# Image 2's statistics ahead of the first convolution, two normalised chunks ahead of a deviation, and statistics' matmuls in column groups

## The diff under test

Three things are changed. On TensorE, `means(2)` and `variances(2)` stand ahead of the first convolution rather than behind it. On ScalarE, image 2's deviation stands behind chunks 8 and 9 of image 1's normalised chunks rather than ahead of them. Each matmul of `means` and `variances`, 128 rows by 128 columns by one element, is written as four of 32 columns each, for every image.

```diff
@@ block.scalar
             for t in range(ON_POOL, NORM_FIRST):
 
-                if t == NORM_FIRST - 2:
-                    deviation(FIRST - 2)
                 normalised_chunk(t).then_inc(second_xn_made, 1)
+            deviation(FIRST - 2)
             act.wait_ge(y_scale_made, 1)
@@ block.tensor
             def means(m):
                 pe.wait_ge(chan_stats_made, m + 1)
                 wait(pe, norm_ready, m)
-                nc.tensor.matmul(stat_ps[:, 2 * (m % 2):2 * (m % 2) + 1], group_mean, chan_stats[:, m % 2, 0:1],
-                                 start=True, stop=True).then_inc(group_mean_made, 1)
+                for j in range(TILES):
+                    own = slice(WIDE * j, WIDE * (j + 1))
+                    mm = nc.tensor.matmul(stat_ps[own, 2 * (m % 2):2 * (m % 2) + 1], group_mean[:, own],
+                                          chan_stats[:, m % 2, 0:1], start=True, stop=True)
+                mm.then_inc(group_mean_made, 1)
 
             def variances(m):
                 pe.wait_ge(spread_made, m + 1)
-                nc.tensor.matmul(stat_ps[:, 2 * (m % 2) + 1:2 * (m % 2) + 2], group_mean, spread[:, :],
-                                 start=True, stop=True).then_inc(group_var_made, 1)
+                for j in range(TILES):
+                    own = slice(WIDE * j, WIDE * (j + 1))
+                    mm = nc.tensor.matmul(stat_ps[own, 2 * (m % 2) + 1:2 * (m % 2) + 2], group_mean[:, own],
+                                          spread[:, :], start=True, stop=True)
+                mm.then_inc(group_var_made, 1)
...
             means(0)
             variances(0)
             warm_up()
-            means(1)
-            variances(1)
+            for m in (1, 2):
+                means(m)
+                variances(m)
             pe.wait_ge(weights_made, TILES)
             for t in range(T):
                 conv(t)
 
-                if t == 0:
-                    means(FIRST - 2)
-                    variances(FIRST - 2)
                 if t == 3:
```

## The computation

```python
def _gn(v, G=32, eps=1e-5):
    B_, C_, H_, W_ = v.shape
    g = v.reshape(B_, G, C_ // G, H_, W_)
    m = jnp.mean(g, axis=(2, 3, 4), keepdims=True)
    s = jnp.var(g, axis=(2, 3, 4), keepdims=True)
    return ((g - m) / jnp.sqrt(s + eps)).reshape(v.shape)

def conv(x, ...):                      # xc, xh, xv, xd1, xd2: slices of x by channel
    yc = _dwconv(xc, cen_tensor)
    yh = _dwconv(xh, dir_tensor[:, None, :])
    yv = _dwconv(xv, dir_tensor[:, :, None])
    yd1 = _dwconv(xd1, dir_tensor[:, :, None] * eye)
    yd2 = _dwconv(xd2, dir_tensor[:, :, None] * eye[:, ::-1])
    mix = lambda Wm, t: jnp.einsum('oc,bchw->bohw', Wm, t)
    out_cen = mix(cen2cen, yc) + mix(par2cen, yh + yv) + mix(dia2cen, yd1 + yd2)
    od_cen = mix(cen2dir, yc)
    out_dirs = [od_cen + mix(dir2dir, t) for t in (yh, yv, yd1, yd2)]
    return jnp.concatenate([out_cen] + out_dirs, axis=1)

return x + conv(_gn(x), ...)
```

## The kernel as it stood

| | |
|---|---|
| time before, median of 3 runs | 257.07 us (257.06 to 258.2) |
| profiled execution: its own time | 255.75 us |
| profiled execution: span of the slowest core | 253.9 us (cores: 247.5 to 253.9) |
| TensorE matmul busy | 214.8 us, 85% of the span |
| VectorE, ScalarE, GpSimd busy | 176.8, 161.0, 144.4 us |
| chain that ended last | TensorE 78%, DMA 6%, VectorE 6%, waits for nothing shown 4% |
| TensorE matmul busy, 32 to 48.17, 48.17 to 53.58, 90 to 200 us | 83%, 0%, 99% |

### Profiler output for the unedited kernel

How to read it: one execution, slowest core, us unless ns; L and a number is a source line. 1 busy time by engine, 2 the same in 40 slices (tenths; PEclk the granted TensorE clock), 3 DMA queues, 4 the chain that set the end, 5 groups by cost and what they waited for, 6 DMA issues and landing times.

```text
span 253.9 us, 9272 instructions; the slowest of 8 cores (247.5 to 253.9 us)
## 1 busy us (share of the span) xinstructions
PE 214.8 (85%) x3916; PEld 154.3 (61%) x3916; DVE 176.8 (70%) x414; ACT 161.0 (63%) x252; POOL 144.4 (57%) x185
## 2 busy tenths in 40 slices
PE   0261087559999899999999999999999999999994
PEld 0221044325767576767667777756676769997792
DVE  3699539937877686878777787877787655554554
ACT  8051526806878787878678787877878788743220
POOL 9378609462484939393847575757575757670000
PEclk9996579958999999999999999999999999999999
DMA  6996903988479899989897989897958484958045
GB/s 153 289 332 213 336 24 112 346 268 279 161 232 359 300 341 320 357 292 359 306 349 261 343 326 336 323 344 287 337 210 319 161 320 153 331 200 322 33 184 190
DMA packets 21496, 67.99 MB, mean 268 GB/s; under 512 B 6480, under 2 KB 7376, under 8 KB 21456
## 3 DMA queue, kind: packets, MB, share of 16 engines
q1 hardware_dynamic: 13776, 52.66, 57.9%
q0 software_dynamic: 7680, 14.75, 17.8%
HBM read 19.05 MB, written 18.87 MB: 149 GB/s over the span
## 4 chain that ended last, share of the span: by engine, by line
PE 78%; DMA 6%; DVE 6%; issue 4%; POOL 2%; ACT 2%; SPq 0%; DVEq 0%; POOLq 0%; ACTq 0%
PE y_ps L693 57%; PE out_ps L706 18%; DMA stacked<-split 4%; DMA images<-x 3%; PE stat_ps L715 2%; PE stat_ps L720 2%; DVE piece_stats L461 2%; ACT split L385 1%; POOL stacked L255 1%; DVE spread L475 1%; DVE y_sb L539 1%; DVE images L546 1%; POOL split L343 1%; DVE norm_scale L498 0%; SPq L280 0%
## 5 line engine op out<-in xcount | busy, mean ns | idle before, releaser
L693 PE MATMUL y_ps<-stacked,conv_w 128*32 128x480 f16 (+1 forms) x2880 | 167.6, 367 | 16.6 <-DMA stacked<-split 8.9
L693 PEld LDWEIGHTS y_ps<-stacked,conv_w 128*32 128x32 f16 x2880 | 106.3, 97 | 52.2 <-issue 21.2
L343 POOL TENSOR_TENSOR split<-xn_piece,split 128x480 f16<-128x480 f32 (+1 forms) x75 | 77.7, 1043 | 74.0 <-ACT split L385 65.3
L539 DVE SCALAR_TENSOR_TENSOR y_sb<-y_ps,y_scale,y_sb 128x480 f16<-128x480 f32 (+1 forms) x80 | 55.6, 696 | 57.6 <-ACT y_sb L400 57.6
L400 ACT ACTIVATE y_sb<-y_ps,y_scale 128x480 f16<-128x480 f32 (+1 forms) x80 | 51.4, 644 | 61.1 <-PE y_ps L693 61.1
L706 PE MATMUL out_ps<-y_sb,mix_w 128*32 128x480 f16 (+1 forms) x960 | 70.0, 361 | 0.1
L385 ACT ACTIVATE split<-images,norm_bias,norm_scale 128x480 f16<-128x480 f32 (+1 forms) x80 | 60.1, 760 | 2.6 <-DVE norm_bias L503 2.6
L379 ACT ACTIVATE xn_piece<-images,norm_bias,norm_scale 128x480 f32<-128x480 f32 (+1 forms) x73 | 55.4, 760 | 0.7 <-DMA stacked<-split 0.7
L255 POOL DMA_DIRECT2D stacked<-split x96 | 52.2, 546 | 2.5 <-PE y_ps L693 0.4
L461 DVE BATCH_NORM_STATS2 piece_stats<-images 128x6 f32<-128x480 f32 (+1 forms) x80 | 49.4, 629 | 4.3 <-DMA images<-x 4.3
L546 DVE SCALAR_TENSOR_TENSOR images<-out_ps,images 128x480 f32<-128x480 f32 (+1 forms) x80 | 50.1, 629 | 0.0
(11 more groups left out here) (41 smaller groups left out, 46.9 us busy)
## 6 DMA issues: line engine op xcount, KB each, us to landing
stacked<-split SPq DMA_DIRECT2D x48, 299.8 KB, 3.3
stacked<-split POOLq DMA_DIRECT2D x96, 149.9 KB, 5.2
images<-x SPq DMA_DIRECT2D x15, 720.0 KB, 9.6
out<-images SPq DMA_DIRECT2D x15, 720.0 KB, 7.3
images<-x SPq DMA_DIRECT2D x15, 432.0 KB, 8.3
out<-images SPq DMA_DIRECT2D x15, 432.0 KB, 4.4
images<-x SPq DMA_DIRECT2D x2, 480.0 KB, 5.4
out<-images SPq DMA_DIRECT2D x4, 240.0 KB, 2.1
```

The costliest lines, as they stand in the source:

```text
L343: nc.gpsimd.tensor_tensor(rows(split[:, m % NR, 1, :], at, ROWS[c]), xn(t).rearrange("p (r w) -> p r w", w=HW), rows(split[:, m % NR, 0, : ...
L539: nc.vector.scalar_tensor_tensor(y_sb[:, t % YS, 1, 0:n], y_ps[:, t % YR, 0:n], y_scale[:, 0:1], y_sb[:, t % YS, 0, 0:n], ALU.mult, ALU.su ...
L693: mm = nc.tensor.matmul(y_ps[WIDE * j:WIDE * (j + 1), t % YR, 0:ROWS[c] * HW], conv_w16[:, j, k, :], rows(stacked[:, m % ER, j, :], BASE + ...
```

## Timing with the edit

The edit saved 3.8% of the run time.

| | before | after |
|---|---|---|
| time, median of 4 runs each | 257.06 us (256.2 to 258.2) | 247.31 us (247.07 to 248.07) |
| ratio, with 95% interval | | 0.9615 (0.9568 to 0.9662) |
| profiled execution: time, span | 255.75, 253.9 us | 247.37, 245.6 us |

A forecast was written before the change was run, and what follows sets the result against it. The prediction took TensorE to set the pace once image 1 flows (over 99% busy from 90 to 200 us), after a 5.41 us pause. Sum: 257.1 - 7.5 (shift) - 1.5 (clock) = 248 us, between 244 and 252.5.

The forecast's parts named there:

- the order of the work: Before image 1's first convolution: GpSimd's copy issues start near 32 us, 7.5 us earlier, and copies land near 46, not 53.5.
- TensorE ready by 44 to 45 us: TensorE before image 1: with image 2's statistics out of the way, image 0's convolutions and mixes end near 44 to 45 us.
- 1.5 us saved by the clock: First convolution and mix behind the pause: a shorter pause keeps the clock up, together up to 2.5 us, 1.5 counted.
- The steady stream behind it is kept whole, so the end moves with it: TensorE behind image 1's first convolution: the stream stays unchanged, so the 7.5 us shift reaches the kernel's end.
- Column groups counted as nothing: Statistics steps on TensorE, 26 of about 0.32 us: groups could overlap neighbours or cost more; nothing counted.
- the way to 273 us: Statistics steps: each group costs a whole step, 26 x 0.95 us is 25 more, less 9 gained; slower: chance 0.05.
- the sum, 248: Whole kernel: 257.1 less 7.5 for the shift and 1.5 for the clock gives 248 us.
- The 9.0 us counted for the order and the clock: Around image 1's first convolution: 7.5 us from the earlier copies plus 1.5 us from the clock.

## Afterwards

### Why the prediction was right, and where it was not

**The main cause is the order of the work, and it was forecast.** The prediction said that image 1's first convolution waited for its shifted copies, that these hung on two normalised chunks which stood on ScalarE behind image 2's deviation, and that the deviation hung on statistics queued on TensorE behind the first convolution. With both moves in the order and the statistics' matmuls as wide as before the kernel took 248.14 us, beside 255.40 before and 247.04 for the whole change on the same chip: 7.3 of 8.4 us. The column groups alone left it between 253.8 and 257.5 us on a chip where before took 255.85. Each link is in the trace: GpSimd issued the copies from 31.05 us rather than 39.50, the last landed 7.7 us earlier in the mean of the eight cores (7.5 were forecast), and the pause before that convolution, 5.41 us on the slowest core, was gone on the slowest core after the change and fell from 3.5 to 1.0 us in the mean of the eight.

**TensorE ready by 44 to 45 us: it held.** The prediction said that image 0's five convolutions and two mixes would be done by then; the second mix ended between 42.7 and 44.1 us on the eight cores.

**1.5 us saved by the clock: only a part of the term was kept.** The prediction counted 1.5 us because a shorter pause would keep TensorE's clock up behind it. Image 1's first convolution did run at a granted clock of 1.00 instead of 0.50. But on the slowest core TensorE then paused for 2.51 us before image 2's first convolution, whose last copy had landed at 60.2 us, and this one ran at 0.54 and took 3.69 us, where one at full clock takes 1.87. On that core the loss had only moved. A lower clock came up there on three of the eight cores: in the mean, from first start to last end, image 1's first convolution fell from 3.2 to 2.1 us and image 2's rose from 2.1 to 2.5.

**"The steady stream behind it is kept whole, so the end moves with it": this step failed.** In the kernel before, image 2's copies had landed 3 to 9 us before TensorE came to need them. After the change TensorE got there 9.7 us earlier in the mean of the eight cores, but these copies landed only 1.1 us earlier, and it waited between 0.4 and 3.1 us on every core. GpSimd issued the last of them 4.3 us earlier (at 49.8 instead of 54.1 us in the mean), but it took 9.2 us to land instead of 6.0, and 6.4 with most of the stores cut out, so the load of the queues took most of the earlier issue back. Further on, waits in the middle of convolutions came up, 3.6 us a core where the kernel before had 0.2.

**Column groups counted as nothing: the size was nearly right, by luck.** These are the statistics' matmuls cut into four of 32 columns. The prediction left open whether they overlap their neighbours or cost four times as much, and gave the latter as the way to 273 us. They overlap: a step, which held the chain for 0.31 us, mostly holds it for 0.05 to 0.12 us. With most of the stores cut out, so that the DMA queues were not full, the groups were worth 7.4 us (236.09 against 243.51), close to 26 steps of 0.25 us. With the stores in, they shortened TensorE's work by 6.9 us and brought 6.6 us of waits, and the time fell by 1.1 us, which is not clear of noise. Had the prediction counted this saving in full, it would have been 6 us too low.

That the sum, 248, came so near 247.31 is in part luck as well. The 9.0 us counted for the order and the clock were 7.3 us where the order was run by itself, the groups, counted as nothing, made up 1.1 us of the rest, and the whole change brought 9.75 us on the first chip and 8.4 on the second.

What the waits in the middle of convolutions are is read from the trace, and no run changed it alone. In the changed kernel they come at the same places of the program on four to seven of the eight cores, such as after the 27th matmul of chunk 30's convolution, the 16th of chunk 40's and the 5th of chunk 50's; 1,002 weight loads and matmuls lie between each and the next, which is four times 250. The queue of instructions moved 33 packets of 16 KB for 8,216 weight loads and matmuls, 249 to a packet (31 for 7,832 before, 253). On the slowest core the waits that ended at 114.11, 140.97 and 154.01 us each ended 1.3 to 1.6 us after such a packet had ended. On all eight cores, behind image 1's first convolution, all 33 waits over 0.3 us in the middle of convolutions and mixes, or ahead of a convolution that is not an image's first, ended 1.2 to 1.6 us after one, and in the second profile of the same kernel all 41. At those places of the program a packet started 3.8 us (the median) after TensorE had come to the packet before it, and 2.0 us after with most stores cut out. The reading is that TensorE stood there without its next instructions, whose packet came late between those of data. The Trainium skill, page "Runtime: NRT & Kernel Launch", section "Instruction fetch mechanics", says that an engine's instructions are refilled in blocks of 16 KiB, 256 instructions, by a DMA queue of its own, and that the cost is "mostly hidden". The size agrees with the trace and the spacing nearly (249 to 253 weight loads and matmuls to a packet); under this load the cost was not hidden. That the groups bring it on because TensorE uses up a packet sooner (with most stores cut out an image's 512 weight loads and matmuls took 12.03 us, and 12.77 us for 488 without the groups, so 5.9 us a packet against 6.6) fits, but was not tried by itself.

### What to carry to other kernels

When an engine stands idle ahead of a saturated stage, follow the idle time back through the program order of every engine: here a short activation that waited for another image's statistics held up two independent chunks behind it, and moving either side of that wait was worth most of the gain (250.6 to 251.0 us with TensorE's order alone, 248.8 to 250.1 with ScalarE's alone, 247.7 and 250.4 with both, 255.85 before on that chip). When you count on such a shift, look at the margin of the next image's data as well: here it was 3 to 9 us, TensorE came 9.7 us earlier and the data 1.1, and a part of the pause came back. Before you count a saving on the busiest engine, see what share the DMA queues have: with the queues near full, 6.6 of 6.9 us freed on TensorE came back as waits, and with most stores cut out the same change brought 7.4 us.

### What the runs showed of the hardware

Statistics matmuls of one element per column group, set among convolutions in the same four groups of 32 columns, ran in between them, and a step of them mostly held the chain for 0.05 to 0.12 us, while one of 128 columns took 0.31 us with nothing beside it. The Trainium skill, page "TensorEngine Tiling (Array Packing)", section "Key Properties", says that "Changing tiling mode (not just tile) drains the TensorE" and that tiles work independently; the trace fits both, though no run separates a drain from the longer weight load (188 against 110 ns).

TensorE's own instructions come in over a DMA queue, in packets of 16 KB. Waits that each end 1.2 to 1.6 us behind such a packet came to 4.1 and 4.2 us a core in the two profiles of the changed kernel, and to nothing with most stores cut out. In the waits' view they carry only the word "issue", as waits for copies often do; what tells them apart is that they fall inside a run of 36 matmuls that has no wait.
